# Splitting both batches' x up front and reordering all five engines of an attention and int8 product kernel

**Trace summary.** How to read it: one execution, slowest core, us unless ns; L and a number is a source line. 1 busy time by engine, 2 the same in 40 slices (tenths; PEclk the granted TensorE clock), 3 DMA queues, 4 the chain that set the end, 5 groups by cost and what they waited for, 6 DMA issues and landing times.

```text
span 140.9 us, 2767 instructions; the slowest of 8 cores (137.3 to 140.9 us)
## 1 busy us (share of the span) xinstructions
PE 117.6 (84%) x786; PEld 79.1 (56%) x788; DVE 98.0 (70%) x191; ACT 75.4 (54%) x127; POOL 61.3 (44%) x71
## 2 busy tenths in 40 slices
PE   5895479997796989999998996999999999969500
PEld 5853258884273737677755662754588877523200
DVE  0167999499999797393167989003599996999920
ACT  0829870587612974514635578537534566984300
POOL 6976879003992000000000008527018999588700
PEclk9999959999999999999999999779999999999955
DMA  2899996890000799000000005000000000014361
GB/s 99 197 291 331 315 271 215 242 343 17 0 2 11 219 212 281 33 0 0 0 0 5 0 2 151 5 0 0 0 5 0 0 2 0 0 44 181 106 245 48
DMA packets 7385, 13.64 MB, mean 97 GB/s; under 512 B 698, under 2 KB 1466, under 8 KB 7364
## 3 DMA queue, kind: packets, MB, share of 16 engines
q1 hardware_dynamic: 7364, 13.39, 31.8%
HBM read 11.29 MB, written 2.11 MB: 95 GB/s over the span
## 4 chain that ended last, share of the span: by engine, by line
PE 51%; DVE 14%; issue 11%; ACT 7%; DMA 7%; SPq 4%; POOL 1%; DVEq 0%; ACTq 0%; POOLq 0%
DMA stage<-in_L_cond_Wk 7%; PE bank L167 6%; PE bank L168 6%; PE bank L169 6%; DVE mx L1146 5%; PE bank L790 4%; PE four_banks L768 3%; PE bank L802 3%; PE four_banks L745 3%; PE four_banks L167 3%; SPq L443 3%; PE four_banks L169 3%; PE four_banks L168 3%; ACT rest_over L963 1%; DVE q_parts L1117 1%
## 5 line engine op out<-in xcount | busy, mean ns | idle before, releaser
L1334 POOL TENSOR_TENSOR O_lo<-stage,O_hi 128x256 fp32r<-128x256 f32 x16 | 11.9, 764 | 43.5 <-PE bank L299 41.3
L1146 DVE TENSOR_REDUCE mx<-four_banks 128x8 f32<-128x1024 f32 x16 | 18.7, 1218 | 8.2 <-PE four_banks L745 8.1
L963 ACT ACTIVATE pr<-four_banks 128x1024 f32<-128x1024 f32 x12 | 12.0, 1025 | 6.6 <-PE four_banks L777 6.6
L198 POOL TENSOR_TENSOR WT<-stage,WT 128x512 fp32r<-128x512 f32 x7 | 11.5, 1664 | 3.0 <-ACT WT L193 3.0
L745 PE MATMUL four_banks<-kb,q_parts 128*128 128x512 f32 x32 | 9.6, 412 | 1.8 <-ACT v L939 0.9
L193 ACT ACTIVATE WT<-stage 128x512 fp32r<-128x512 f32 x12 | 9.5, 794 | 1.5 <-DMA stage<-in_L_cond_Wv 0.6
L198 DVE TENSOR_TENSOR xT_lo<-stage,xT_hi 128x512 fp32r<-128x512 f32 x4 | 5.0, 1253 | 6.9 <-ACT xT_hi L193 6.9
L430 POOL TENSOR_TENSOR stage<-tiles_over,stage 128x512 f32<-128x512 f32 x6 | 8.3, 1392 | 1.7 <-DVE tiles_over L423 1.6
L198 POOL TENSOR_TENSOR xT_lo<-stage,xT_hi 128x512 fp32r<-128x512 f32 x4 | 5.0, 1291 | 9.2 <-ACT xT_hi L193 9.2
L339 DVE SCALAR_TENSOR_TENSOR tiles_over<-bank,rinv,gain_shift 128x512 f32<-128x512 f32 x4 | 3.0, 747 | 8.6 <-POOL rinv L332 8.6
L745 PEld LDWEIGHTS four_banks<-kb,q_parts 128*128 128x128 f32 x32 | 5.5, 188 | 4.8 <-issue 4.0
(11 more groups left out here) (167 smaller groups left out, 332.5 us busy)
## 6 DMA issues: line engine op xcount, KB each, us to landing
stage<-in_x SPq DMA_DIRECT2D x2, 1024.0 KB, 8.7
out<-stage SPq DMA_DIRECT2D x7, 256.0 KB, 2.3
stage<-in_xT SPq DMA_DIRECT2D x4, 256.0 KB, 7.3
stage<-in_L_cond_Wq SPq DMA_DIRECT2D x4, 256.0 KB, 7.5
stage<-in_L_cond_Wk SPq DMA_DIRECT2D x4, 256.0 KB, 9.4
stage<-in_L_cond_Wv SPq DMA_DIRECT2D x4, 256.0 KB, 9.7
stage<-in_xT SPq DMA_DIRECT2D x1, 1024.0 KB, 8.3
stage<-in_L_cond_Wo SPq DMA_DIRECT2D x1, 1024.0 KB, 7.1
```

The lines of the kernel that those rows point to most:

```text
L198: ns.tensor_tensor(ordered(n, part_lo(n, k)), raw_ordered(n, k), ordered(n, part_hi(n, k).bitcast(F32)), ALU.subtract).then_inc(s_lo[n][k], 1)
L963: nc.scalar.activation(pr[:, heads, :], four_banks[:, heads, :], ACT.Exp, scale=SCALE).then_inc(a_ex, 1)
L1146: nc.vector.reduce_max(mx[:, tiles, :, c], four_banks[:, tiles, :].rearrange("p t (r k) -> p t r k", k=P), AX.X).then_inc(s_mx, 1)
L1334: nc.gpsimd.tensor_tensor(O_lo[:, g, tok], ou(b, g, tok), O_hi[:, g, tok].bitcast(F32), ALU.subtract).then_inc(n_olo, 1)
```

**Timings so far.**

| | before |
|---|---|
| time, median of 3 runs | 142.04 us (141.72 to 142.85) |
| the profiled execution's own time | 142.44 us |
| its span on the slowest core (core 6) | 140.9 us |
| TensorE matmuls busy | 117.6 us (84%) |
| VectorE busy | 98.0 us (70%) |
| ScalarE busy | 75.4 us (54%) |
| GpSimd busy | 61.3 us (44%) |
| spans of the 8 cores | 137.3 to 140.9 us |
| their mean granted TensorE clock | 0.951 to 0.983 |

**Reference program.**

```python
def proj(W):                       # x: (16, 512, 512), 16 heads of 32
    return (x @ W.T).reshape(B, S, H, D).transpose(0, 2, 1, 3)
q, k, v = proj(Wq), proj(Wk), proj(Wv)
scores = jnp.einsum('bhsd,bhtd->bhst', q, k) * scale
scores = jnp.where(mask[None, None, :, :], -jnp.inf, scores)   # mask: most keys of all rows are True
attn = jax.nn.softmax(scores, axis=-1)
out = jnp.einsum('bhst,bhtd->bhsd', attn, v).transpose(0, 2, 1, 3).reshape(B, S, E) @ Wo.T
xn = out / jnp.sqrt(jnp.mean(out * out, -1, keepdims=True) + 1e-6) * rms_scale
shift, sc = jnp.split(silu(conditioning) @ Wc.T + bc, 2, axis=-1)
xn = xn * (1.0 + sc[:, None, :]) + shift[:, None, :]
# int8 product: rows of xn and columns of rhs are scaled by max|.|/127, rounded, multiplied
return x + (q_xn @ q_rhs).astype(jnp.float32) * xn_scale * rhs_scale
```

**Patch.** The parts of x get a memory with room for both batches, so x of batch 1 is loaded and split in the common part, chunk by chunk over the slot of x of batch 0, ahead of wv. The common part also takes in the rounding of the keys and queries of batch 0, the selections that gather the unmasked keys, and the first two query blocks of batch 1; for this the flag is raised between them. wo and rhs move to other slots, the mask is transferred behind the four chunks of x and wq, its casts and counting matmuls stand later, and a ScalarE operation of one element on constants stands ahead of the first split. The tiles of the attention are no longer tied to the scope of the fast path. The orders of all engines behind the branch are written anew, in the tail too: GpSimd's shifts of tiles (0,0) and (0,2) go to VectorE, and roundings change places between VectorE and ScalarE.

```diff
-        xT_hi = sb("xT_hi", [P, KC, S], F32R)
-        xT_lo = sb("xT_lo", [P, KC, S], F32R)
+        xT = sb("xT", [P, B, 2, KC, S], F32R)
...
-        SLOT = {"x0": 0, "wq": 1, "wk": 2, "wv": 3, "x1": 1, "wo": 2, "rhs": 0}
+        SLOT = {"x0": 0, "wq": 1, "wk": 2, "wv": 3, "x1": 0, "wo": 1, "rhs": 2, "x1_again": 0, "wo_spare": 1}
...
+        def load_by_chunk_over(eng, old, n, src):
+
+            for k in range(KC):
+                eng.wait_ge(s_lo[old][k], 1)
+                eng.dma_start(raw(n, k), src[k * P:(k + 1) * P, :]).then_inc(s_in[n][k], 16)
...
         def setup_sync(sp):
             for k in range(KC):
-                for n, src in (("x0", xT[0]), ("wq", wqT)):
+                for n, src in (("x0", xT_in[0]), ("wq", wqT)):
                     sp.dma_start(raw(n, k), src[k * P:(k + 1) * P, :]).then_inc(s_in[n][k], 16)
-                if k == 0:
-                    sp.dma_start(mask8[:, :, :], mask.rearrange("(c p) n -> p c n", p=P)).then_inc(mask_in, 16)
+            sp.dma_start(mask8[:, :, :], mask.rearrange("(c p) n -> p c n", p=P)).then_inc(mask_in, 16)
             load(sp, "wk", wkT)
+            load_by_chunk_over(sp, "x0", "x1", xT_in[1])
             load(sp, "wv", wvT)
...
-            load_over(sp, "wq", "x1", xT[1])
-            load_over(sp, "wk", "wo", woT)
-            load_over(sp, "x0", "rhs", rhsT)
...
+            load_over(sp, "wq", "wo", woT)
+            load_over(sp, "wk", "rhs", rhsT)
...
             fill_blocks(pool)
-            for k in range(1, KC):
-                split_lo(pool, nc.gpsimd, "wq", k)
-            for k in range(KC):
-                split_lo(pool, nc.gpsimd, "wv", k)
+            split_lo(pool, nc.gpsimd, "x0", 0)
+            split_lo(pool, nc.gpsimd, "wq", 3)
+            split_lo(pool, nc.gpsimd, "wk", 0)
+            split_lo(pool, nc.gpsimd, "wk", 3)
+            split_lo(pool, nc.gpsimd, "x1", 0)
+            split_lo(pool, nc.gpsimd, "wv", 0)
+            split_lo(pool, nc.gpsimd, "wv", 1)
+            split_lo(pool, nc.gpsimd, "wv", 2)
+            split_lo(pool, nc.gpsimd, "wv", 3)
...
+            act.wait_ge(dve_const, 1)
+            nc.scalar.activation(table_junk[:, :], ones_b[:, 0:1], ACT.Copy)
...
+            q_high(act, 0, 0, bank[4])
+            q_high(act, 0, 1, bank[5])
+            q_high(act, 0, 2, bank[6])
+            split_hi(act, "wv", 2)
+            q_high(act, 0, 3, bank[7])
+            keys_high(act, 0, bank[2])
+            split_hi(act, "wv", 3)
...
+            split_lo(dve, nc.vector, "wq", 0)
+            split_lo(dve, nc.vector, "x0", 1)
+            split_lo(dve, nc.vector, "wq", 1)
+            split_lo(dve, nc.vector, "x0", 2)
+            split_lo(dve, nc.vector, "wq", 2)
+            split_lo(dve, nc.vector, "x0", 3)
+            for k in range(ST):
+                cast_mask(k)
+            split_lo(dve, nc.vector, "wk", 1)
+            split_lo(dve, nc.vector, "wk", 2)
+            split_lo(dve, nc.vector, "x1", 1)
+            split_lo(dve, nc.vector, "x1", 2)
+            split_lo(dve, nc.vector, "x1", 3)
+            count_rows()
+            q_low(dve, 0, 0, bank[4])
+            sum_rows()
+            q_low(dve, 0, 1, bank[5])
+            raise_flag()
+            keys_low(dve, 0, bank[2])
+            select_keys()
+            select_sums()
+            q_low(dve, 0, 2, bank[6])
+            gather_keys()
+            gather_valid()
+            q_low(dve, 0, 3, bank[7])
...
             first_queries(0)
             first_queries(1)
...
             first_queries(2)
+            count_mask()
+            first_queries(3)
             keys(pe, 0, bank[2])
-            first_queries(3)
+            queries(pe, 1, 0, bank[3])
+            pe.wait_ge(q_lo, n4(0, 1))
+            queries(pe, 1, 1, bank[5])
...
                 key_blocks(0)
-                values(0)
                 key_remainders(0)
+                next_queries(1, 2)
                 max_scores(0, 0, 0)
                 max_scores(0, 0, 1)
-                mod_products(pe, place("MOD", 0))
+                values(0)
                 max_scores(0, 1, 0)
                 max_scores(0, 1, 1)
                 max_scores(0, 2, 0)
                 maxima_rows(0, 0)
                 max_scores(0, 2, 1)
-                all_split(pe, "x1")
-                keys(pe, 1, place("K", 1))
+                next_keys(1)
                 scores(0, 0)
-                queries(1, 0)
+                next_queries(1, 3)
```

More of the change, by code:

```diff
@@ L15, with adaln_ffn_kernel @@
 ROUND = 12582912.0
-def adaln_ffn_kernel(nc, xT, x, condT, mask, wqT, wkT, wvT, woT, rms_scale, wcT, bc, rhsT, out):
+def adaln_ffn_kernel(nc, xT_in, x, condT, mask, wqT, wkT, wvT, woT, rms_scale, wcT, bc, rhsT, out):
     P = 128
@@ L58, in adaln_ffn_kernel @@
             ctx.enter_context(nc.psum_tensor(f"bank{i}", [P, 512], F32)) for i in range(4, 8)]
-        WQ, WK, WV, WO = range(4)
+        WQ, WK, WV = range(3)
         with ExitStack() as projecting:
@@ L118, in adaln_ffn_kernel @@
         sq_junk = sb("sq_junk", [P, E], BF16, late)
-        SLOT = {"x0": 0, "wq": 1, "wk": 2, "wv": 3, "x1": 1, "wo": 2, "rhs": 0}
+        ROWS = KC * 2
+        Q_SLOTS = 6
+        attending = ExitStack()
+        kl = sb("kl", [P, E], F32R, attending)
+        gather = sb("gather", [P, P], F32R, attending)
+        sums_at = sb("sums_at", [P, D + ROWS - 1], F32, attending)
+        kb = sb("kb", [P, B, KC, HG, P], F32R, attending)
+        kT_lo = sb("kT_lo", [P, B, KC, P], F32R, attending)
+        minus_max = sb("minus_max", [P, KC, P], F32R, attending)
+        v = sb("v", [P, B, E], F32, attending)
+        q_parts = sb("q_parts", [P, Q_SLOTS, 2, S], F32R, attending)
+        mx = sb("mx", [P, ST, HG, D], F32, attending)
+        mrow = sb("mrow", [P, 2, S], F32R, attending)
+        pr_first = sb("pr", [P, HG, S], F32, attending)
+        attending.close()
+        SLOT = {"x0": 0, "wq": 1, "wk": 2, "wv": 3, "x1": 0, "wo": 1, "rhs": 2, "x1_again": 0, "wo_spare": 1}
         PARTS = ("x0", "wq", "wk", "wv", "x1", "wo")
-        s_in = {n: [sem(f"in_{n}{k}") for k in range(1 if n in ("x1", "wo", "rhs") else KC)] for n in PARTS + ("rhs",)}
+        s_in = {n: [sem(f"in_{n}{k}") for k in range(1 if n in ("wo", "rhs") else KC)]
+                for n in ("x0", "wq", "wk", "wv", "x1", "wo", "rhs")}
+        s_in["x1_again"], s_in["wo_spare"] = s_in["x1"], s_in["wo"]
         s_hi = {n: sem(f"hi_{n}") for n in PARTS}
         s_lo = {n: [sem(f"lo_{n}{k}") for k in range(KC)] for n in PARTS}
-        W_OF = {"wq": WQ, "wk": WK, "wv": WV, "wo": WO}
+        s_hi["wo_spare"], s_lo["wo_spare"] = s_hi["wo"], s_lo["wo"]
+        W_OF = {"wq": WQ, "wk": WK, "wv": WV}
         def raw(n, k):
@@ L131, in part_hi, with part, x_hi, x_lo @@
         def part_hi(n, k):
-            return hi(W_OF[n], k) if n in W_OF else xT_hi[:, k, :]
+            return part(n, 0, k)
         def part_lo(n, k):
-            return lo(W_OF[n], k) if n in W_OF else xT_lo[:, k, :]
+            return part(n, 1, k)
+        def part(n, low, k):
+            if n in ("x0", "x1", "x1_again"):
+                return xT[:, 1 if n == "x1" else 0, low, k, :]
+            return {"wo": WT_o, "wo_spare": xT[:, 1, :, :, :]}[n][:, low, k, :] if n[:2] == "wo" else \
+                WT[:, W_OF[n], low, k, :]
         def hi(m, k):
-            return WT_o[:, 0, k, :] if m == WO else WT[:, m, 0, k, :]
+            return WT[:, m, 0, k, :]
         def lo(m, k):
-            return WT_o[:, 1, k, :] if m == WO else WT[:, m, 1, k, :]
+            return WT[:, m, 1, k, :]
+        def x_hi(b, k):
+            return xT[:, b, 0, k, :]
+        def x_lo(b, k):
+            return xT[:, b, 1, k, :]
         mask_in, small_in, mod_out = sem("mask_in"), sem("small_in"), sem("mod_out")
@@ L437, in all_stored, with n4, q_of, keys @@
             sp.wait_ge(t_st, 16 * transfers)
+        kn_hi, kn_lo, g_ready = sem("kn_hi"), sem("kn_lo"), sem("g_ready")
+        q_hi, q_lo = sem("q_hi"), sem("q_lo")
+        COMMON_QUERIES = 2
+        def n4(b, c):
+            return KC * b + c + 1
+        def q_of(b, c):
+            n = KC * b + c
+            return q_parts[:, n, :, :] if n < Q_SLOTS else xT[:, 0, 0, 2 * (n - Q_SLOTS):2 * (n - Q_SLOTS) + 2, :]
+        def keys(pe, b, psum):
+            def arrived(k):
+                if b == 0:
+                    pe.wait_ge(s_lo["wk"][k], 1)
+            last_keys = slice(S - P, S)
+            product3(psum[:, :], lambda k: x_hi(b, k)[:, last_keys], lambda k: x_lo(b, k)[:, last_keys],
+                     lambda k: hi(WK, k), lambda k: lo(WK, k), arrived).then_inc(k_mm, 1)
@@ new lines, in queries, with arrived, q_high @@
+        def queries(pe, b, c, psum):
+            def arrived(k):
+                if c == 0:
+                    pe.wait_ge(s_lo["x1"][k], 1)
+            cols = slice(c * P, (c + 1) * P)
+            product3(psum[:, :], lambda k: hi(WQ, k)[:, cols], lambda k: lo(WQ, k)[:, cols],
```

(164 more changed lines are left out.)

461 lines of the change are left out of this document (211 added, 250 removed), and 11 rows, old and new, of the table WORK.

**Estimate beforehand.** It took TensorE's matmul stream as the bound, with gains only from holes ahead of about 53 us: 8 us of holes, less 2 us at the start and about 2 us of remaining waits, gave 4 us: 138.0 us, range 134.3 to 141.8.

**After the run.** Change in run time: -4.0%.

The changed kernel takes 136.68 us (median of 4 runs, 136.16 to 137.94), and the kernel before, run again with it, 142.44 us (4 runs, 141.72 to 143.64). The ratio is 0.960, with a 95% interval of 0.950 to 0.970: 5.8 us less. Spans of the eight cores fell from 137.3 to 140.9 us to 130.7 to 134.5 us.

What follows compares the result with a forecast made beforehand.

Steps and rivals of the forecast that it cites:

- The sum: Whole kernel: 8 us of holes, less 2 us at the start and about 2 us of remaining waits, gives 4 us.
- other holes: TensorE before 54 us: waits of 0.89 us for the value copy, 0.43 for maxima, some 0.6 at 43, 44, 52.
- two that stay: About 2 us of TensorE's holes were expected to stay as waits for maxima.
- I put that at 4 us: After the second query chunk: TensorE's 2.83 us wait for the mask's cast plus slow-clock matmuls, put at 4 us.
- late first low products: At the start: low half of the first x chunk follows GpSimd's fills; products start near 11.7 us, about 2 us lost.
- The third block, the values and the next keys then fill waits for maxima: Behind the common part's two query blocks of batch 1: further TensorE work fills waits for maxima; no separate size given.
- VectorE's three more splits: VectorE, already full from 15 to 20 us, takes three more splits; no size given.
- For the tail I count nothing: Tail of the kernel: no gain counted.
- The other side: Ahead of the final products: VectorE, with GpSimd's shifts, makes saved time waits; with late start 143.5 us; slower by over 1%: 0.11.

**Why the prediction was right, and where its reasons were not.**

The main cause of the gain is that the change lets TensorE do query blocks of batch 1 early, in time in which it would otherwise wait for what the maxima need. With only the first three of them (36 matmuls) put back behind the first transposed scores, the kernel took 146.63 us, a ratio of 1.025 to the kernel before instead of 0.960. TensorE then waited 4.1 us for the matrix that gathers the keys and ran five microseconds at a granted clock of 0.51. The blocks hold 8.2 us of matmuls (36 at 0.227 us) and delay the first maxima by 3.0 us: of two kernels on the same chip these start at 36.6 us without the blocks ahead of them and at 39.7 us with them. This shows that the gain needs the blocks; that they would give it by themselves is not shown, since the change's own order puts the selections behind the keys and so opens part of that wait.

- **The sum: 4 us gained ahead of the tail, 138.0 us.** Right. The time was 136.68 us, and at the last sums of exponentials, where both kernels have done the same matmuls, the changed one is 4.2 us ahead (94.7 against 98.9 us, medians of the cores). What is missing to the measured 5.8 us lies behind that. That the terms add up to the measured 4 us is luck in part: the mask's wait, put at 4 us, gave nothing here, while the rest of the order gave about 6 us (4.2 measured, and some 2 lost at the start) where the prediction had 2, four of other holes less two that stay.
- **"I put that at 4 us", the wait for the mask's cast and the slow clock behind it.** The hole was real: with the mask's move alone the kernel before took 140.49 us beside 143.52 us, 3.0 us less. But it is not this change's gain. With the mask put back early the changed kernel took 136.65 us, and unaltered on the same chip 136.62 us. This step failed: it added up holes as if each stayed where it was, while the late start pushes TensorE past the time at which the casts are done, so the same microseconds were counted as gained here and as lost at the start.
- **About 2 us lost to the late first low products.** About right, 2.0 to 2.7 us of the time. With that split on VectorE the kernel took 135.50 us, a ratio of 0.946 to the kernel before (0.935 to 0.957), against ratios of 0.964 and 0.960. The hole itself was 2.6 to 5.3 us on the eight cores, with half clock behind it on six of them: on the slowest the low products started at 13.05 us and not near 11.7, since the last fill ended at 11.09 us and the split took 1.71 us. With the early start part of that was lost again on the slowest core, where TensorE waited later, 1.3 us for the mask and 2.9 us for VectorE.
- **"The third block, the values and the next keys then fill waits for maxima".** Right, and the term that was sized too small: corrected for the matmuls moved, the changed kernel is 1.2 us ahead at the first maxima and 3.5 us at the first weighed values.
- **VectorE's three more splits.** Named, but without a price (the code has two more, eleven instead of nine). They do not set the first maxima. These start 4.2 us later than before (37.2 against 33.0 us) because TensorE starts its low products late and has 24 matmuls more to do: on the slowest core it runs from 13.05 us to the first maxima without a wait, while VectorE stood idle for 1.65 us ahead of the keys' low half.
- **"For the tail I count nothing".** Too low by 1.2 to 1.4 us, which arise behind the last product: 5.6 us from its start to the end against 6.9 us. With the old order of the tail put back it was 5.3 us, and with the new order and an early mask 6.7 us, so the order is not the reason, and the reason is open. What the old order did cost is 0.9 us between the last sums and the last product.
- **The other side, 143.5 us by VectorE turning the saved time into later waits.** It did not come: from the last sums to the last product both kernels take 32.6 us.

**What to carry to other kernels.**

Where one engine's chain sets the time of a stretch, look for work of another batch that the idle engine can do there, and load its operands first; what counts is not the hole's length but whether work for it is at hand. Holes that share a cause or follow each other are not added: a late start can hide a later wait, so each is priced with the others in place. Compare two orders at marks where both have done the same work, and correct for the work moved across a mark.

**What the runs showed of the hardware.**

The granted clock was not only at full and half of 2.4 GHz. On the chip that ran four of the variants (the query blocks late, the late mask alone, the first low half on VectorE, the old tail) it also stood between them, at 0.81, on all eight cores; it did not in the traces of the kernel before, of the changed kernel and of the one with the early mask, which were taken in other comparisons. The busy time by stretch of the kernel with the late mask alone, then two of its matmuls (slowest core):

```profile
15.00:20.00 5.00, 5.00 (x25) 3.55 (x25) 5.00 (x10) 3.89 (x7) 1.89 (x2) 0.90 1.03 320
20.00:25.00 5.00, 5.00 (x20) 3.85 (x18) 3.24 (x17) 3.41 (x6) 4.48 (x4) 0.81 0.95 270
```

```profile
18.86 0.43 PE L168 MATMUL four_banks<-WT,xT_hi 128*128 128x512 f32 x1
19.13 0.43 PE L169 MATMUL four_banks<-WT,xT_lo 128*128 128x512 f32 x1
```

TensorE was busy throughout, and its matmuls of 512 columns followed each other every 0.26 us, against 0.23 us at full and 0.43 us at half clock. The Trainium skill, "TensorE: Matmul & The Clock Gate", Part 1, tells of a peak-current limiter at 13/16 of the clock; the 0.81 here agrees with that figure.

Low halves of 128x512 on VectorE took 1.07 us, but about twice that beside GpSimd's. Timeline of VectorE in the changed kernel, core 7:

```profile
9.56 1.07 DVE L230 TENSOR_TENSOR WT<-stage,WT 128x512 fp32r<-128x512 f32 x1 [1.18 <-ACT WT L225]
...
11.55 2.08 DVE L230 TENSOR_TENSOR WT<-stage,WT 128x512 fp32r<-128x512 f32 x1
13.55 1.97 DVE L230 TENSOR_TENSOR xT<-stage,xT 128x512 fp32r<-128x512 f32 x1
```

GpSimd's own splits ran from 11.06 and 13.12 us for 1.71 and 1.84 us. The Trainium skill, "SBUF — State Buffer", "SBUF: two separate sides", says that a VectorE operation with two SBUF inputs and a GpSimd operation that reads SBUF lock each other out of a shared port for a whole instruction; the rows of the splits agree with it, and no run here took GpSimd's split away from beside them alone. Beside GpSimd's selections the slowdown was on one side only: VectorE's split from 10.57 us still took 1.06 us, while the selection from 9.89 us took 1.20 us, against 0.63 us for the one from 9.06 us, when VectorE was idle.
